# A two-block diffusion transformer: context value products in batches of eight groups

### What is the reference?

```
# block 0: 16 heads of 16; block 1: 16 heads of 64 with rotary positions.
# x (32, 100, 256), context (32, 361, 192), all float32.
x = x + (attend(heads(h1 @ Wq), heads(h1 @ Wk), heads(h1 @ Wv)) @ W_proj + b_proj)    # self, 100 keys
x = x + (attend(heads(h2 @ W_q), heads(ctx @ W_k), heads(ctx @ W_v)) @ W_out + b_out) # cross, 361 keys
x = x + (gelu(h3 @ W_fc1 + b_fc1) @ W_fc2 + b_fc2)
# h1, h2, h3: layer norms of x, scaled and shifted by the condition

def attend(q, k, v):
    sim = einsum('bhid,bhjd->bhij', q, k) * HD ** -0.5
    return einsum('bhij,bhjd->bhid', softmax(sim), v)
```

### What was edited?

Cross groups are now taken in batches of eight, and a batch is made in the turn in which its last pair is turned (two groups behind the scores, where it was four). Self groups keep batches of two and the distance of four. The buffer of turned probabilities keeps 2400 words, but is cut by the kind of group: a self pair takes 800 words, so three fit; a cross pair takes 600, so four fit, one whole batch. The order within a batch stays: block 0 issues the products of four groups in turn, block 1 those of two. The timetable of dense steps and the list of pairs whose turned probabilities ScalarE copies (26 pairs, now 33 of 80) are new as well; only a few lines of the timetable are shown.

```diff
@@ -63,7 +63,7 @@
 SELF_HEADS = 4
 TILE_ORDER = [0, 2, 1, 3]
 HEADS_OF = {"self": SELF_HEADS, "cross": 1}
-VALUE_GROUPS = {"self": 2, "cross": 4}
+VALUE_GROUPS = {"self": 2, "cross": 8}
 KEYS_OF = {"self": N, "cross": M}
 PARTS = [1, 2]
 STAGE_PARTS = 2
@@ -72,9 +72,10 @@
 PART_COLS = [w // p for w, p in zip(WIDTH, PARTS)]
 DENSE_BANKS, ATTENTION_BANKS = 3, 4
 PROBS, ROPE_SLOTS = 3, 3
-TURNED_PROBS = 6
+TURNED_WORDS = 2400
 SUM_SLOTS, INVERSE_SLOTS = 2, 2
-TURN, VALUES, OUT = 2, 4, 5
+TURN, OUT = 2, 5
+VALUES = {"self": 4, "cross": 2}
 PAIRED = 2
 MOD_AT = [(0, 2 * C, 4 * C), (0, 0, 2 * C)]
 
@@ -130,132 +131,137 @@
...
-   24: cv/0/1/1 st/0/3/1 bias/0/3/1 bias/0/2/1 qs/0/1/0 nm/0/2/1
-   25: r2/0/0/0
...
-   35: n2/0/0/0
-   36: qs/0/1/1 cv/0/2/0 b2/0/0/0
-   40: o2/0/0/0 bias/0/0/1
...
-   45: qs/0/2/0 ws/1/0/3 st/0/0/2 ck/0/2/1
-   46: r2/0/1/0
...
-   90: ck/1/0/4! cv/1/0/2 ks/1/0/3! qs/1/0/1! ck/1/0/5! n2/0/3/0! bias/0/2/2 nm/0/2/2 qs/1/0/2 cv/1/0/3 b2/0/3/0
...
-  116: ks/1/1/5 o1/1/3/1 st/1/3/1 bias/1/1/1 bias/1/2/1 nm/1/2/1 qs/1/1/2 cv/1/1/3
...
-  124: ck/1/2/0 cst/1/3/0 n2/1/1/0 q2/1/b/1 ck/1/2/1 ks/1/2/0
...
-  148: ck/1/3/6 cv/1/3/3
-  149: o2/1/2/1 qs/1/3/3 ks/1/3/5 r2/1/3/0
...
-  174: f1/1/c/1 bias/1/3/2 f2/1/2/0 t/1/d/2
...
...
+   24: st/0/3/1 nm/0/3/1 bias/0/1/1 ws/1/0/1 qs/0/1/0 r2/0/0/0 nm/0/2/1
...
+   35: qs/0/1/1
+   38: bias/0/2/1 qs/0/2/0 n2/0/0/0! qs/0/2/1
+   40: b2/0/0/0
+   42: ws/1/0/2 o2/0/0/0
...
+   46: r2/0/1/0 st/0/0/2 cv/0/2/0
...
+   90: ck/1/0/4! cv/1/0/2 ks/1/0/3! qs/1/0/1! cv/1/0/3 n2/0/3/0! ck/1/0/5! b2/0/3/0 qs/1/0/2
...
+  116: st/1/2/1 o1/1/3/0 cnm/1/2/0 ks/1/1/4! qs/1/1/2! ks/1/1/5! ck/1/1/6! cv/1/1/2 cv/1/1/3 o1/1/3/1 qs/1/1/3
...
+  124: st/1/0/2 q2/1/b/1 o2/1/1/0 ks/1/2/0 ck/1/2/1
...
+  148: qs/1/3/2 cv/1/3/1
+  149: cv/1/3/2 ks/1/3/5 ks/1/3/6 cv/1/3/3
...
+  171: n2/1/3/1!
+  173: f1/1/c/0 o2/1/3/1 st/1/3/2 f1/1/c/1 nm/1/3/2 bias/1/2/2 f2/1/2/0 t/1/d/2 f2/1/2/1 bias/1/3/2
...
 ACT_COPIES = """
-    20 24 30 34 38 46 52 72 74 76 86 88 90 92 94 96 112 114 116 122 128 132 140 142 150 156
+    22 24 30 34 38 46 52 60 62 68 70 72 76 80 88 90 100 102 106 110 112 114 118 122 124 128 130 132 140 142 146
+    150 152
 """
@@ -443,7 +449,7 @@
         v_self = carve(N, 2, WIDTH[1])
         stage = view(v_start, P, WIDTH[1])
         swapped = carve(P, ROPE_SLOTS, PER_BANK * T)
-        prob, probT = carve(P, PROBS, SELF_HEADS * N), carve(MP, TURNED_PROBS, SELF_HEADS * N)
+        prob, probT = carve(P, PROBS, SELF_HEADS * N), carve(MP, TURNED_WORDS)
         ctx_start = used[0]
         ctxT = carve(KC, 2, CC, M)
         ctx_in, ctx_whole = view(ctx_start, MP, NM, WIDE), view(ctx_start + NM * WIDE, P, M)
@@ -637,19 +643,23 @@
 
             return slice(half * ROWTILE, min((half + 1) * ROWTILE, N))
 
+        def turned_probs_of(n):
+
+            words = PAIRED * N * (SELF_HEADS if plan.groups[n][1] == "self" else NM)
+            at_ = n // PAIRED % (TURNED_WORDS // words) * words
+            return probT[:, at_:at_ + words]
+
         def turned_probs(n, t):
 
+            kind = plan.groups[n][1]
+            chunks, rows_ = (SELF_HEADS, N) if kind == "self" else (NM, MCH[t][1])
+            at_ = (n % PAIRED * chunks + t) * N
+            return turned_probs_of(n)[0:rows_, at_:at_ + N]
+
+        def turned_copies(n):
+
             if plan.groups[n][1] == "self":
-                return probT[0:N, n % TURNED_PROBS, t * N:(t + 1) * N]
-            at_ = (n % PAIRED * NM + t) * N
-            pair_ = probT[:, n % TURNED_PROBS - n % PAIRED:][:, 0:PAIRED].rearrange("p s c -> p (s c)")
-            return pair_[0:MCH[t][1], at_:at_ + N]
-
-        def turned_copies(n):
-
-            slots = probT[:, n % TURNED_PROBS:n % TURNED_PROBS + PAIRED]
-            if plan.groups[n][1] == "self":
-                pair_ = slots[0:N].rearrange("p s (k q) -> p (s k) q", q=N)
+                pair_ = turned_probs_of(n)[0:N].rearrange("p (k q) -> p k q", q=N)
                 copies = []
                 for half in range(ROWTILES):
                     q = self_rows(half)
@@ -660,8 +670,7 @@
             turned = turned_of(n)
             src = bass.AP(turned.tensor, turned.offset,
                           [turned.ap[0], [BANK + HALF - (N - ROWTILE), ROWTILES], [ROWTILE, PAIRED * NM], [1, HALF]])
-            dst = slots.rearrange("p s c -> p (s c)")[:, 0:PAIRED * NM * N]
-            return [(dst.rearrange("p (t h q) -> p h t q", h=ROWTILES, q=HALF), src)]
+            return [(turned_probs_of(n).rearrange("p (t h q) -> p h t q", h=ROWTILES, q=HALF), src)]
 
         first_loads = {"cond": (condT, a["condT"]), "cols": (cols, a["cols"]), "ident": (ident, a["ident"]),
                  "wada": (wada[:, :, 0:4 * P], a["wada"][:, :, 0:4 * P]),
@@ -1547,7 +1556,7 @@
                         pe.wait_ge(act_done, ACTS["v", L, s, p])
                     else:
                         pe.wait_ge(act_done, ACTS["cv", L, s, 1 if L == 0 else p * NM + NM - 1])
-                    step = 2 if L else len(batch)
+                    step = 2 if L else min(len(batch), P // QUARTER)
                     for m in batch[::step]:
                         for products in zip(*(value_products(m + k) for k in range(step))):
                             for acc, vals, probs, start, stop in products:
@@ -1567,9 +1576,10 @@
                     for m in (n, n + 1):
                         for step in plan.of["L"].get(m, []):
                             dense_step(step).then_inc(dense_ready, 1)
-                    for m in (n - VALUES, n - VALUES + 1):
-                        if 0 <= m < NG:
-                            values(m)
+                    for kind, behind in VALUES.items():
+                        for m in (n - behind, n - behind + 1):
+                            if 0 <= m < NG and plan.groups[m][1] == kind:
+                                values(m)
 
 
 # ---- launch: each core's sequences, and the weights for all; the host lays arrays out, nothing else ----
```

More of the change, by code:

```diff
@@ L132 @@
 TIMETABLE = """
[L133 to L145, removed]
-   20: o1/0/2/0 b1/0/3/0
-   22: st/0/2/1 ws/1/0/0!
-   23: o1/0/3/0
-   24: cv/0/1/1 st/0/3/1 bias/0/3/1 bias/0/2/1 qs/0/1/0 nm/0/2/1
-   25: r2/0/0/0
[L151 to L155, removed]
-   35: n2/0/0/0
-   36: qs/0/1/1 cv/0/2/0 b2/0/0/0
-   40: o2/0/0/0 bias/0/0/1
-   41: ws/1/0/2
-   45: qs/0/2/0 ws/1/0/3 st/0/0/2 ck/0/2/1
@@ L161 @@
-   46: r2/0/1/0
[L162 to L180, removed]
-   76: o1/1/1/1 st/1/1/1
[L182 to L191, removed]
-   90: ck/1/0/4! cv/1/0/2 ks/1/0/3! qs/1/0/1! ck/1/0/5! n2/0/3/0! bias/0/2/2 nm/0/2/2 qs/1/0/2 cv/1/0/3 b2/0/3/0
@@ L193 @@
[L193 to L211, removed]
-  116: ks/1/1/5 o1/1/3/1 st/1/3/1 bias/1/1/1 bias/1/2/1 nm/1/2/1 qs/1/1/2 cv/1/1/3
-  117: r2/1/1/0
@@ L239 @@
-  149: o2/1/2/1 qs/1/3/3 ks/1/3/5 r2/1/3/0
[L240 to L250, removed]
-  174: f1/1/c/1 bias/1/3/2 f2/1/2/0 t/1/d/2
-  175: f2/1/2/1 f1/1/d/0 f1/1/d/1
-  179: f2/1/3/0
-  184: f2/1/3/1
+   -1: st/0/1/0 st/0/0/0 silu nm/0/1/0 nm/0/0/0 mod0a mod0at foldb st/0/3/0 t/0/a/0 nm/0/3/0 st/0/2/0 foldv nm/0/2/0
+      foldbt q/0/a/0 k/0/a/0 t/0/b/0
+    0: v/0/0/0 bias/0/0/0
+    1: q/0/b/0 foldk
+    2: v/0/1/0 bias/0/2/0 mod1 bias/0/1/0
+    4: k/0/b/0 r1/0/0/0
+    6: r1/0/1/0
+    7: n1/0/0/0 ck/0/1/0
+    8: ck/0/0/0 mod0b
+    9: b1/0/0/0
@@ new lines @@
+   10: n1/0/1/0 b1/0/1/0 o1/0/0/0 st/0/0/1 v/0/2/0
+   12: o1/0/1/0 r1/0/2/0 bias/0/3/0 st/0/1/1 nm/0/0/1 mod0bt qs/0/0/0 nm/0/1/1 cv/0/0/0 v/0/3/0 t/0/a/1 ck/0/0/1!
+      cv/0/0/1 qs/0/0/1 q2/0/a/0! r1/0/3/0
+   14: mod1t bias/0/0/1 n1/0/2/0! cv/0/1/0
+   16: ck/0/1/1 b1/0/2/0
+   19: n1/0/3/0 ws/1/0/0
+   20: o1/0/2/0 b1/0/3/0
+   22: o1/0/3/0 st/0/2/1
+   24: st/0/3/1 nm/0/3/1 bias/0/1/1 ws/1/0/1 qs/0/1/0 r2/0/0/0 nm/0/2/1
+   26: cv/0/1/1
+   28: bias/0/3/1 t/0/b/1
+   31: ck/0/2/0
+   34: q2/0/b/0!
@@ new lines @@
+   35: qs/0/1/1
+   38: bias/0/2/1 qs/0/2/0 n2/0/0/0! qs/0/2/1
+   40: b2/0/0/0
+   42: ws/1/0/2 o2/0/0/0
+   44: ws/1/0/3!
+   46: r2/0/1/0 st/0/0/2 cv/0/2/0
+   50: nm/0/0/2
+   51: n2/0/1/0! b2/0/1/0 ck/0/2/1
+   52: o2/0/1/0 st/0/1/2 ws/1/0/4!
+   53: bias/0/0/2
+   54: cv/0/3/0 nm/0/1/2 bias/0/1/2
+   55: t/0/a/2 cv/0/2/1
+   56: ws/1/0/5 f1/0/a/0
+   58: qs/0/3/0 f1/0/a/1 f1/0/a/2 f1/0/a/3 ws/1/0/6 f2/0/0/0 ws/1/0/7 f2/0/0/1 st/1/0/0 f2/0/1/0 nm/1/0/0 f2/0/1/1
+      ck/0/3/0 ck/0/3/1 st/1/1/0 nm/1/1/0
@@ new lines @@
+   59: t/1/a/0
+   60: k/1/a/0! q/1/a/0!
+   62: k/1/a/1! hot/0/1/0 q/1/a/1! cv/0/3/1 k/1/a/2! q/1/a/2!
+   63: k/1/a/3!
+   64: q/1/a/3! hot/0/0/0 cst/1/0/0 v/1/0/0
+   65: v/1/0/1 v/1/1/0
+   66: n2/0/2/0! v/1/1/1 b2/0/2/0 r2/0/2/0
+   68: n1/1/0/0 cnm/1/0/0 o2/0/2/0
+   70: n1/1/0/1 r1/1/0/0 o1/1/0/0 ct/1/0/0
+   71: bias/1/0/0
+   72: r1/1/0/1 n1/1/1/0! r1/1/1/0 bias/1/1/0 o1/1/0/1 ct/1/0/1
+   73: r1/1/1/1
+   74: st/1/0/1 n1/1/1/1! o1/1/1/0
+   75: qs/0/3/1 nm/1/0/1
+   76: o1/1/1/1 st/1/1/1
@@ new lines @@
+   78: nm/1/1/1 ck/1/0/0 t/1/a/1
```

(75 more changed lines are left out.)

### Where does the old version spend its time?

One profiled execution on the slowest core, in us unless ns is written; L12 is line 12 of the kernel. 1 busy time (PEld: TensorE's weight loads), 2 busy tenths in 40 slices (PEclk: granted clock), 3 DMA queues, 4 the chain that ended last, 5 costly groups with the idle time before them and its releaser, 6 DMA issues.

```text
span 431.8 us, 11020 instructions; the slowest of 8 cores (427.6 to 432.1 us)
## 1 busy us (share of the span) xinstructions
PE 400.4 (93%) x4021; PEld 323.1 (75%) x4021; DVE 305.3 (71%) x722; ACT 279.9 (65%) x894; POOL 200.6 (46%) x234
## 2 busy tenths in 40 slices
PE   0999998988999989998999999999989999999997
PEld 0677776766777847886778886888878788888786
DVE  4357768668536756789884799788899986878631
ACT  1299867877865447675784745865854689856541
POOL 5002142526304975335844389565459636462310
PEclk9999999999999997999999999999999999999999
DMA  7990019621100210000000510000010000000000
GB/s 209 283 319 6 10 41 333 220 61 50 50 2 0 97 37 3 20 19 2 1 2 2 204 36 2 2 3 2 0 36 3 2 0 2 2 2 0 3 19 20
DMA packets 11064, 22.69 MB, mean 53 GB/s; under 512 B 4016, under 2 KB 7328, under 8 KB 9604
## 3 DMA queue, kind: packets, MB, share of 16 engines
q1 hardware_dynamic: 10448, 21.58, 16.5%
q10 hardware_dynamic: 564, 0.41, 0.4%
HBM read 21.58 MB, written 0.41 MB: 51 GB/s over the span
## 4 chain that ended last, share of the span: by engine, by line
PE 69%; DVE 17%; ACT 7%; issue 4%; DMA 2%; POOL 1%; SPq 0%; DVEq 0%; ACTq 0%; POOLq 0%
PE dense L1285 43%; PE attention L1488 11%; PE features_out L1554 6%; DVE arena L1075 6%; ACT arena L1030 4%; PE attention L1505 4%; DVE arena L1083 4%; DVE arena L1153 2%; DMA arena<-in_wada 2%; PE dense L1419 2%; PE attention L1500 1%; PE dense L1361 1%; DVE arena L1155 1%; PE dense L1292 1%; ACT L1016 1%
## 5 line engine op out<-in xcount | busy, mean ns | idle before, releaser
L1285 PE MATMUL dense<-arena 128*128 128x200 f32 (+7 forms) x832 | 184.3, 371 | 3.2 <-ACT arena L893 1.4
L1285 PEld LDWEIGHTS dense<-arena 128*128 128x128 f32 (+4 forms) x832 | 134.6, 181 | 31.3 <-issue 6.9
L1030 ACT ACTIVATE arena<-attention,arena 128x361 f32<-128x361 f32 (+1 forms) x256 | 113.0, 458 | 43.5 <-DVE arena L1075 43.0
L1075 DVE TENSOR_REDUCE arena<-attention 128x1 f32<-128x361 f32 (+1 forms) x160 | 78.8, 534 | 33.5 <-PE attention L1488 33.0
L806 POOL TENSOR_TENSOR arena<-arena 128x361 f32<-128x361 f32 (+1 forms) x56 | 60.8, 1086 | 55.7 <-DVE arena L1155 53.7
L807 POOL TENSOR_TENSOR arena<-arena 128x361 f32<-128x361 f32 (+1 forms) x56 | 60.5, 1080 | 4.4
L1488 PE MATMUL attention<-kc,q_split 64*128 64x362 f32 x384 | 49.0, 360 | 8.9 <-DVE arena L1083 6.3
L1030 ACT ACTIVATION_READ_ACCUMULATOR arena<-attention,arena 128x1 f32 (+1 forms) x256 | 53.2, 208 | 0.0
L794 POOL TENSOR_TENSOR arena<-arena 100x1 f32<-100x1 f32 (+1 forms) x28 | 18.3, 653 | 70.0 <-DVE arena L1107 69.6
L1153 DVE TENSOR_TENSOR arena<-arena 128x361 f32<-128x361 f32 (+1 forms) x56 | 41.0, 732 | 13.8 <-ACT arena L869 10.4
L1488 PEld LDWEIGHTS attention<-kc,q_split 64*128 64x128 f32 x384 | 29.7, 184 | 23.7 <-DVE arena L1083 12.2
(11 more groups left out here) (84 smaller groups left out, 464.8 us busy)
## 6 DMA issues: line engine op xcount, KB each, us to landing
arena<-in_w_f SPq DMA_DIRECT2D x4, 1024.0 KB, 12.3
arena<-in_ctxT SPq DMA_DIRECT2D x4, 270.8 KB, 8.6
arena<-in_wmod SPq DMA_DIRECT2D x1, 1024.0 KB, 10.3
arena<-in_wada SPq DMA_DIRECT2D x1, 1024.0 KB, 13.8
arena<-in_w_q SPq DMA_DIRECT2D x1, 1024.0 KB, 9.7
arena<-in_w_k SPq DMA_DIRECT2D x1, 1024.0 KB, 11.9
arena<-in_w_v SPq DMA_DIRECT2D x1, 1024.0 KB, 14.6
arena<-in_w_o SPq DMA_DIRECT2D x1, 1024.0 KB, 17.1
```

What stands on the lines that cost most here:

```text
L1030: ins = nc.scalar.activation(prob[0:rows_, n % PROBS, k * keys:(k + 1) * keys], score_of(n)[0:rows_, k * keys:(k + 1) * keys], ACT.Exp, bi ...
L1075: nc.vector.tensor_reduce(negmax[0:rows_, n % ATTENTION_BANKS, 0:heads], score_of(n)[0:rows_, 0:heads * keys].rearrange("p (h k) -> p h k" ...
L1285: mm = nc.tensor.matmul(out_, stationary, moving, start=(n == 0), stop=(n == len(pairs) - 1))
```

### How fast was the old version?

| | |
|---|---|
| time, median of 2 runs | 435.15 us (433.59 to 436.71) |
| profiled execution, its own time | 433.86 us |
| its span on the page (slowest of 8 cores: 427.6 to 432.1) | 431.8 us |
| TensorE matmul busy | 400.4 us, 93% |
| VectorE / ScalarE / GpSimd busy | 305.3 / 279.9 / 200.6 us |
| chain that ended last, share of TensorE | 69% |
| in the chain: dense products / scores / value products | 43% / 11% / 6% |

### Faster or slower?

New time over old: 1.0141, so slower.

The changed kernel took 440.33 us (median of 11 runs), the kernel before, in the same runs, 433.82 us (median of 10). The ratio is 1.0141 (95% interval 1.0115 to 1.0167): slower by 1.4%. The profiled execution of the changed kernel took 442.24 us, that of the kernel before 433.86 us.

A forecast was written before the change was run, and what follows sets the result against it. TensorE was taken as the bound, its matmuls busy 400.4 us, 93% of the span. From 435.15 us, merging took off 2.4, the shorter distance added 2 and ScalarE's copies took off 2: 432.7 us, range 426.5 to 439 us.

The forecast's parts named there:

- Merging batches returns 2.4 us, at most 3.9 us: TensorE's cross value products: 32 batches become 16, each merge saving 0.15 us, 2.4 us in all; at most 0.24 us each, 3.9 us.
- The shorter distance loses 0.5 us in four of the batches, 2 us: Batches now wait for the copy just made unless a dense step covers it, least in block 0's cross stage: 2 us lost.
- The rearranged dense steps: New timetable: gives most later-stage batches a covering dense step; no cost in the sum, only in the slower case.
- the outer case: All 16 batches wait a whole 0.67 us copy, dense steps uncover as much: about 446 us; slower by over 2%, chance 0.09.
- More copies on ScalarE take 2 us off the scores' waiting: Seven more copies on ScalarE relieve VectorE, taking some 2 us off the 6.7 us that scores wait for its copies.

### Why was the prediction wrong?

Forecast were 432.7 us, half a per cent faster, and a range up to 439 us. Measured were 440.33 us, 1.4% slower. The main cause is in block 0's context attention: between groups 16 and 60 the changed kernel takes 80.1 us where the kernel before takes 73.6 us, at the full clock, because TensorE stands still for 7.6 us more and does only 1.2 us less work. Half of that, 3.8 us, are value products that wait for the copy of the pair just turned; two kinds of dense steps wait 2.6 us more than before, and scores wait 1.3 us more for copies. Putting the old batches and the old timetable back for this part alone, and keeping the change behind it, gave 432.12 us, 0.5% faster than before (ratio 0.9951).

- *Merging batches returns 2.4 us, at most 3.9 us.* The mechanism was right and the size too careful: the busy time of value products fell from 43.9 to 40.0 us on the slowest cores, 0.5 us of it because the kernel before made some at the lower clock; on cores at the full clock it fell from 43.4 to 40.0 us, by 3.4 us. The Trainium skill, TensorEngine Tiling (Array Packing), "Key Properties", states that a change of the tiling mode drains the array. By that rule half as many batches mean fewer drains; the trace agrees with fewer and longer runs being cheaper, and doesn't separate a drain from the start of a run. But less work is worth something only where TensorE is the limit. Behind group 72, mostly block 1 and full of dense steps, value products fell from 28.5 to 26.4 us and the stretch became 2.2 us shorter. In block 0's context attention the work that went became a hole.
- *The shorter distance loses 0.5 us in four of the batches, 2 us.* This step failed. In that stage each batch waited 0.95 us for the copy of the pair just turned, 3.8 us for four, as no dense step stood beside it. Worse, only the batch was priced and not the turns that it left. The batch of four had been in every second turn, and needed only copies long finished. With the new batches and the old timetable and list of copies, scores waited 7.1 us for VectorE's copy in this stage instead of 3.4 us, and the stage took 76.6 instead of 73.6 us: 3.0 us lost net of the work saved.
- *The rearranged dense steps were taken as free*, but for the outer case. They were not: in that stage a transpose step of normalised rows waited 2.1 us for VectorE (0.6 us before), and a dense product 1.1 us for the second block's modulation on VectorE (not at all before), which the new timetable puts at slot 14 instead of 7. That these steps were put too close behind what they need is read from the trace; it was not isolated. With the new batches, the new timetable costs 3.5 us more in this stage than the old one (80.1 against 76.6 us).
- *More copies on ScalarE take 2 us off the scores' waiting.* That step failed too: 6.7 us became 6.3 us, and 0.8 us of waiting for ScalarE's copies came beside it. Half of the waiting was in block 0's stage (3.4 us between groups 16 and 60), where the new list gives ScalarE no more pairs than the old one, seven of 22; there it grew to 3.9 us. And the scores of the next pair wait for the copy, whichever engine makes it.
- *The lower clock was not in the sum.* Between groups 16 and 60 it fell on none of the eight cores before and on seven after; behind a wait of 1.32 us the granted clock was 0.50 for about 7 us, though another core had the same wait and kept 1.00. On average over the cores that cost about 2.5 us between groups 16 and 72. Letting half of each block 0 batch go ahead of the last copies took 1.9 us off the stage at the full clock, and still the kernel took 443.11 us (ratio 1.0208), since two cores ran at a mean clock of 0.973. Why the clock falls on some cores and not on others is open.
- *The slower side was thought of* as 16 batches with a whole copy uncovered each and as much again from the dense steps, 446 us. The sum counts only the first half, 10.7 us; both would be about 456 us. The kind of loss was right, the number was not: on the slowest core value products waited for a copy five times, four times for ScalarE's (3.8 us) and once for VectorE's (0.8 us), as dense steps covered the rest.

Only in part explained is why the new timetable with block 0's old batches takes as much as 84.5 us in that stage. Its trace shows value products waiting 1.2 us for a normalising step that the new timetable puts at slot 38 instead of 35 (n2/0/0/0) and 1.1 us for a copy of context values at slot 55 instead of 48 (cv/0/2/1), both right ahead of an old batch, and scores waiting 6.6 us for copies where it was 3.4 us. Left open is whether some timetable makes batches of eight pay there. Batches of eight at distance four were not tried; the buffer holds one such batch and no further pair.

### What carries over to other kernels?

Work that is ready early is a filler, and its place is behind the step whose consumer must wait. Before pooling such work into fewer, larger pieces, look at every turn that loses its piece, not only at the turn that gets the large one. Where one stage is bound by an engine's work and another by the latency of a loop across engines, the same change can gain in one and lose in the other, so it should be judged, and made, by stage. And a change in the order of work can't be tested without the timetable that belongs to it: here the new batches alone cost 4.5% and the new timetable alone 3.9%, the two together 1.4%.

### What did the runs show of the hardware?

- TensorE's granted clock fell after short waits: in the changed kernel, core 2, after 1.32 us of standing still, with several waits of 0.3 to 1 us before it, and then it was 0.50 for about 7 us. Core 4 had the same waits and kept 1.00. Cores with the same program differed, so a stage of one kernel took 118.0 us on one core and 126.2 us on another (groups 16 to 72, half of the batch early).
- The normalising operation on VectorE, 100x256, took 0.41 us 17 times of 24 (changed kernel, core 4), 0.76 us three times where GpSimd's addition on 100x256 ran beside it, and 1.03 to 1.39 us four times where GpSimd's operation on 64x512 or 128x512 did. From VectorE's and GpSimd's timelines of the changed kernel, core 4:

```profile
137.19 1.38 DVE L1197 TENSOR_SCALAR arena<-arena 100x256 f32<-100x256 f32 x1 [0.81 <-POOL arena L803]
```

```profile
137.16 2.61 POOL L843 TENSOR_TENSOR cv_split<-arena,cv_split 64x512 fp32r<-64x512 f32 x2
```
